# A fused state-space and expert layer: the order of work ahead of the scan, and where GpSimd's softplus steps stand in it

## The diff under test

Seven edits. (1) The two halves of the x projection write different partitions (0 to 32 and 64 to 96) of one PSUM bank in place of two banks. (2) All 33 rows of the x projection's result go to the scratch tensor, and xdt, the dt row on all partitions, comes from there by a DMA in place of a product's copy by ScalarE; the broadcast of B is six pieces with a semaphore each in place of four. (3) The idle products of PE (WARM_SOFTPLUS) stand ahead of C's transposes. (4) The input projection takes its three kinds of product one after the other, each with its own wait. (5) ScalarE's second square root stands ahead of the first half's xn_high; POOL's first w_in low part waits for the norms. (6) The diagonal matrices of D are made by POOL, not VectorE. (7) The steps of the softplus and POOL's operations for it stand at other units; the relu step comes ahead of the logarithm.

```diff
+XP_BANK = 2
+B_PIECES = ((0, 1), (1, 2), (2, 4), (4, 8), (8, 12), (12, 16))
...
+def softplus_at(u):
+    q, k = divmod(u, NS)
+    if k >= 10:
+        return q + 2, {10: (0,), 12: (1,), 14: (2, 3)}[k]
+    if q == 0:
+        return 1, {0: (0,), 2: (1, 2), 4: (3, 4), 6: (5,), 8: ()}[k]
+    return q + 1, {0: (4,), 2: (5,), 4: (), 6: (), 8: ()}[k]
+
+def b_piece(n):
+    return sum(b <= n for _, b in B_PIECES)
...
-            sp.dma_start(b_scratch, xs[0:NS, :]).then_inc(s_bw, 16)
+            sp.dma_start(b_scratch, xs[:]).then_inc(s_bw, 16)
             sp.wait_ge(s_bw, 16)
             sp.wait_ge(s_winl, 2)
-            for k in range(4):
-                if k:
-                    sp.wait_ge(s_bbc, 16 * k)
-                if k == 2:
+            for k, (a, b) in enumerate(B_PIECES):
+                if a == NS // 2:
                     sp.wait_ge(s_inp, 2 * NQ)
-                src = b_scratch[4 * k:4 * k + 4, :].rearrange("(a n) t -> a n t", a=1).to_broadcast([P, 4, TOK])
-                sp.dma_start(bbc[:, 4 * k:4 * k + 4, :], src).then_inc(s_bbc, 16)
+                src = b_scratch[a:b, :].rearrange("(a n) t -> a n t", a=1).to_broadcast([P, b - a, TOK])
+                sp.dma_start(bbc[:, a:b, :], src).then_inc(s_bbc[k], 16)
+                if a == 2:
+                    sp.dma_start(xdt[:], b_scratch[NX - 1:NX, :].to_broadcast([P, TOK])).then_inc(s_xdt, 16)
...
-                    if j == 0:
-                        pe.wait_ge(s_xnl, KD * (h + 1))
                     cols = slice(h * HALF, (h + 1) * HALF)
-                    for k in range(KD):
-                        for n, (w, r) in enumerate(((winh, xnh), (winh, xnl), (winl, xnh))):
+                    for n, (w, r) in enumerate(((winh, xnh), (winh, xnl), (winl, xnh))):
+                        for k in range(KD):
+                            if j == 0 and n == 0:
+                                pe.wait_ge(s_xnh, KD * h + k + 1)
+                            if j == 0 and n == 1:
+                                pe.wait_ge(s_xnl, KD * h + k + 1)
+                            if j == 0 and n == 2:
+                                pe.wait_ge(s_winl, 1)
...
-                    mm = nc.tensor.matmul(ps[0:NX, 2 + h, :], par[:, OFF_XP + j * NX:OFF_XP + (j + 1) * NX],
-                                          xc[:, j, h * HALF:(h + 1) * HALF], start=(j == 0), stop=(j == NQ - 1))
+                    mm = nc.tensor.matmul(ps[h * HR:h * HR + NX, XP_BANK, :], par[:, OFF_XP + j * NX:OFF_XP + (j + 1) * NX],
+                                          xc[:, j, h * HALF:(h + 1) * HALF], start=(j == 0), stop=(j == NQ - 1),
+                                          skip_group_check=True)
...
+            keep_warm(WARM_SOFTPLUS, 0, xc[:, 0, 0:HALF], HALF).then_inc(s_warm, 1)
             c_turned()
-            keep_warm(WARM_SOFTPLUS, 0, xc[:, 0, 0:HALF], HALF).then_inc(s_warm, 1)
...
             deviations_x(0)
             w_in_high(0)
+            deviations_x(1)
             act.wait_ge(s_par, 16)
             xn_high(0)
-            deviations_x(1)
...
             softplus(0)
-            nc.scalar.copy(xdt[:], pair(1)).then_inc(s_xdt, 1)
             silu_z(2)
...
-                if u // NS + 1 < NQ and u % NS < 10:
-                    softplus(u // NS + 1, ((0,), (1, 2), (3,), (4,), (5,))[u % NS // 2])
+                block_of, steps = softplus_at(u)
+                if block_of < NQ:
+                    softplus(block_of, steps)
...
                 pool.wait_ge(s_winh, g + 1)
+                if g == 0:
+                    pool.wait_ge(s_xn, NT)
...
+            for q in range(NQ):
+                last = nc.gpsimd.tensor_scalar(ddiag[:, q, :], idn[:], par[:, OFF_DP + q:OFF_DP + q + 1], None, ALU.mult)
...
-                    if q == 0 and k % 4 == 0:
-                        pool.wait_ge(s_bbc, 4 * k + 16)
-                    if q + 1 < NQ and k in (13, 14, 15):
-                        (low_bits, corrected, make_dt)[k - 13](q + 1)
+                    if q == 0:
+                        pool.wait_ge(s_bbc[b_piece(k)], 16)
+                    if q + 1 < NQ:
+                        if k == (8 if q else 10):
+                            low_bits(q + 1)
+                        if k == (10 if q else 11):
+                            corrected(q + 1)
+                        if k == (11 if q else 12):
+                            make_dt(q + 1)
+                        if k == 14:
+                            make_dtu(q + 1)
                     if q or k:
                         dbu_unit(NS * q + k)
-                if q + 1 < NQ:
-                    make_dtu(q + 1)
```

More of the change, by code:

```diff
@@ L265, in build @@
         y_d = nc.dram_tensor("expert_rows", [YROWS, D], F32, kind="Internal").ap()
-        b_scratch = nc.dram_tensor("b_scratch", [NS, TOK], F32, kind="Internal").ap()
+        b_scratch = nc.dram_tensor("b_scratch", [NX, TOK], F32, kind="Internal").ap()
         s_x = [sem(f"x_loaded{g}") for g in range(NH)]
@@ L275, in build @@
         s_bw = sem("b_rows_stored")
-        s_bbc = sem("b_broadcast")
+        s_bbc = [sem(f"b_broadcast{k}") for k in range(len(B_PIECES))]
         s_out = sem("out_stored")
@@ L513, in x_proj @@
                 for h in range(NH):
-                    mm = nc.tensor.matmul(ps[0:NX, 2 + h, :], par[:, OFF_XP + j * NX:OFF_XP + (j + 1) * NX],
-                                          xc[:, j, h * HALF:(h + 1) * HALF], start=(j == 0), stop=(j == NQ - 1))
+                    mm = nc.tensor.matmul(ps[h * HR:h * HR + NX, XP_BANK, :], par[:, OFF_XP + j * NX:OFF_XP + (j + 1) * NX],
+                                          xc[:, j, h * HALF:(h + 1) * HALF], start=(j == 0), stop=(j == NQ - 1),
+                                          skip_group_check=True)
                     if j == NQ - 1:
                         mm.then_inc(s_xp[h], 1)
-            pe.wait_ge(s_winl, 1)
+            pe.wait_ge(s_winh, 1)
             pe.wait_ge(s_par, 16)
@@ L538, in _ @@
                 pe.wait_ge(s_xs[h], 1)
+            for h in range(NH):
                 mm = nc.tensor.matmul(ps[:, 2 + h, :], selrow, xs[:, h * HALF:(h + 1) * HALF], start=True, stop=True)
@@ L930, in softplus @@
                         act.wait_ge(s_dt, q)
+                        act.wait_ge(s_xdt, 16)
                     nc.scalar.activation(sp_abs[:], row, ACT.Abs, scale=sc, bias=bi).then_inc(act_sp, 1)
@@ L938, in softplus @@
                 if 3 in steps:
+                    nc.scalar.activation(sp_relu[:], row, ACT.Relu, scale=sc, bias=bi).then_inc(act_sp, 1)
+                if 4 in steps:
                     act.wait_ge(act_sp, n + 3)
                     nc.scalar.activation(sp_abs[:], sp_w[:], ACT.Ln).then_inc(act_sp, 1)
-                if 4 in steps:
-                    nc.scalar.activation(sp_relu[:], row, ACT.Relu, scale=sc, bias=bi).then_inc(act_sp, 1)
                 if 5 in steps:
@@ L959, in _ @@
             act.wait_ge(s_xp[0], 1)
-            nc.scalar.copy(xs[:, 0:HALF], ps[0:NX, 2, :]).then_inc(s_xs[0], 1)
+            nc.scalar.copy(xs[:, 0:HALF], ps[0:NX, XP_BANK, :]).then_inc(s_xs[0], 1)
             nc.scalar.preload_act_table_set("natural_log_exp_and_others")
@@ L998, in _ @@
             act.wait_ge(s_a, 1)
-            act.wait_ge(s_xdt, 1)
             for u in range(3):
@@ L1160, in _ @@
                 pool.wait_ge(s_winh, g + 1)
+                if g == 0:
+                    pool.wait_ge(s_xn, NT)
                 nc.gpsimd.tensor_tensor(winl[:, :, rows], win[:, :, rows], winh[:, :, rows].bitcast(F32),
                                         ALU.subtract).then_inc(s_winl, 1)
+            pool.wait_ge(s_id, 16)
+            pool.wait_ge(s_par, 16)
+            for q in range(NQ):
+                last = nc.gpsimd.tensor_scalar(ddiag[:, q, :], idn[:], par[:, OFF_DP + q:OFF_DP + q + 1], None, ALU.mult)
+            last.then_inc(s_dd, 1)
             for t in range(NT):
@@ L1341, in _ @@
             xn_low(1)
-            for q in range(NQ):
-                last = nc.vector.tensor_scalar(ddiag[:, q, :], idn[:], par[:, OFF_DP + q:OFF_DP + q + 1], None, ALU.mult)
-            last.then_inc(s_dd, 1)
             for j in range(NQ):
@@ L1361, in _ @@
             dve.wait_ge(s_xp[1], 1)
-            nc.vector.tensor_copy(xs[:, HALF:TOK], ps[0:NX, 3, :]).then_inc(s_xs[1], 1)
+            nc.vector.tensor_copy(xs[:, HALF:TOK], ps[HR:HR + NX, XP_BANK, :]).then_inc(s_xs[1], 1)
             for h in range(NH):
@@ L1376, in correction @@
             def correction(q):
-                dve.wait_ge(act_sp, 4)
+                dve.wait_ge(act_sp, 3)
                 nc.vector.scalar_tensor_tensor(out=sp_exp[:], in0=sp_w[:], scalar=1.0, in1=sp_exp[:],
@@ L1381, in corrected @@
             def corrected(q):
-                dve.wait_ge(act_sp, 5)
+                dve.wait_ge(act_sp, 4)
                 dve.wait_ge(s_cor, 2 * q + 1)
@@ L1419, in _ @@
             dve.wait_ge(s_z, 2)
-            dve.wait_ge(s_xdt, 1)
```

(3 more changed lines are left out.)

## The program it belongs to

```python
x  = _layernorm(x)
xn = x * rsqrt(mean(x * x) + EPS) * norm_w
x_inner, z = split(xn @ in_proj_w.T)                # 512 + 512 columns
xc = silu(causal_conv1d(x_inner, conv_w) + conv_b)   # 4 taps
x_ssm = xc @ x_proj_w.T                              # 33 columns: B (16), C (16), one for dt
dt = softplus(x_ssm[..., -1:] * dt_w[:, 0] + dt_b)
# for each of 16 states n:  h = exp(dt * A[n]) * h + dt * xc * B[n];  y += h * C[n]
y = (y + D_param * xc) * silu(z)
out = y @ out_proj_w.T
```

## The kernel as it stood

| | before |
|---|---|
| median of 3 runs | 616.89 us (615.54 to 618.69) |
| the profiled execution, its own time | 617.05 us |
| its span in the profile | 615.2 us |
| PE busy | 548.4 us (89%) |
| DVE busy | 453.0 us (74%) |
| ACT busy | 367.8 us (60%) |
| POOL busy | 373.8 us (61%) |
| first scan instruction starts | 60.04 us |

### One profiled run, no edit

One profiled execution on the slowest core, in us unless ns is written; L12 is line 12 of the kernel. 1 busy time (PEld: TensorE's weight loads), 2 busy tenths in 40 slices (PEclk: granted clock), 3 DMA queues, 4 the chain that ended last, 5 costly groups with the idle time before them and its releaser, 6 DMA issues.

```text
span 615.2 us, 10404 instructions
## 1 busy us (share of the span) xinstructions
PE 548.4 (89%) x3239; PEld 349.8 (57%) x3239; DVE 453.0 (74%) x905; ACT 367.8 (60%) x674; POOL 373.8 (61%) x275
## 2 busy tenths in 40 slices
PE   5997899699689789999989879999999999999493
PEld 4753576376467567577679535555555554455182
DVE  6964997899699799969784345767676766676364
ACT  3665997598399567514642645666666665666112
POOL 1704879988987998320210346777777776776343
PEclk9997999899799989999995998999999999999888
DMA  6027400000000000394161494333233333333292
GB/s 213 1 73 307 176 1 0 1 0 2 1 2 1 1 1 0 102 418 188 35 218 44 145 407 154 93 107 103 88 106 105 108 96 99 104 99 94 92 427 97
DMA packets 20337, 66.25 MB, mean 108 GB/s; under 512 B 5276, under 2 KB 8778, under 8 KB 18748
## 3 DMA queue, kind: packets, MB, share of 16 engines
q1 hardware_dynamic: 10508, 42.76, 18.1%
q0 software_dynamic: 7680, 21.51, 11.4%
q10 hardware_dynamic: 2096, 1.31, 0.7%
HBM read 54.75 MB, written 12.91 MB: 110 GB/s over the span
## 4 chain that ended last, share of the span: by engine, by line
PE 50%; DVE 13%; ACT 10%; DMA 9%; POOL 9%; issue 8%; SPq 1%; DVEq 0%; POOLq 0%; ACTq 0%
PE ps L818 13%; PE ps L841 11%; DVE hs L1402 5%; PE ps L831 4%; ACT hct L991 4%; DMA yall<-expert_rows 3%; DMA xg<-token_rows,gidx 3%; POOL dbu L1178 3%; PE ps L480 3%; PE ps L572 3%; PE ps L507 3%; PE ps L805 3%; DVE hs L1408 3%; PE ps L669 2%; PE ps L711 2%
## 5 line engine op out<-in xcount | busy, mean ns | idle before, releaser
L1178 POOL TENSOR_TENSOR dbu<-dtu,bbc 128x1024 f32<-128x1024 f32 x63 | 147.0, 2359 | 38.8 <-DVE dtu L1418 22.1
L1402 DVE TENSOR_TENSOR_SCAN hs<-ps,dbu 128x1024 f32<-128x1024 f32 x64 | 143.8, 2277 | 14.4 <-POOL dbu L1178 7.3
L1122 ACT COPY second<-wexp 128x1216 f32 x80 | 96.5, 1206 | 57.0 <-PE ps L841 56.7
L1245 POOL DMA_INDIRECT expert_rows<-yb,sidx x80 | 80.8, 1009 | 50.0 <-issue 28.7
L1238 POOL DMA_INDIRECT xg<-token_rows,gidx x80 | 78.7, 984 | 53.1 <-DVE gidx L1633 20.9
L818 PE MATMUL ps<-wexp,xt 128*64 x320 | 108.8, 462 | 1.8 <-issue 1.2
L818 PE MATMUL ps<-second,xt 128*64 128x352 f32 x320 | 108.8, 462 | 0.0
L841 PE MATMUL ps<-wexp,hT 88*64 x320 | 86.5, 393 | 0.0
L841 PE MATMUL ps<-second,hT 88*64 88x256 f32 x320 | 86.4, 393 | 0.0
L982 ACT ACTIVATE ps<-dt,a_sb 128x1020 f32<-128x1020 f32 x64 | 71.1, 1141 | 25.0 <-DVE hs L1402 19.2
L991 ACT ACTIVATE hct<-ps,token_c 128x128 f32<-128x128 f32 x248 | 67.3, 386 | 25.0 <-PE ps L582 25.0
(11 more groups left out here) (221 smaller groups left out, 920.0 us busy)
## 6 DMA issues: line engine op xcount, KB each, us to landing
wexp<-w_exp SPq DMA_DIRECT2D x32, 608.0 KB, 10.6
bbc<-b_scratch SPq DMA_DIRECT2D x4, 2048.0 KB, 7.0
yall<-expert_rows SPq DMA_DIRECT2D x8, 1024.0 KB, 11.6
xg<-token_rows,gidx POOLq DMA_INDIRECT x80
expert_rows<-yb,sidx POOLq DMA_INDIRECT x80, 2.4
wraw<-w_shared SPq DMA_DIRECT2D x3, 384.0 KB, 3.6
x_sb<-x SPq DMA_DIRECT2D x2, 512.0 KB, 4.4
win<-w_in SPq DMA_DIRECT2D x2, 512.0 KB, 7.3
```

The lines of the kernel that those rows point to most:

```text
L1122: nc.scalar.copy(second[:, j % WBUF, :], wexp[:, bass.ds(at, WE)]).then_inc(s_sec, 1)
L1178: nc.gpsimd.tensor_tensor(dbu[:, u % 4, :], dtu[:, u // NS % 2, :], bbc[:, u % NS, :], ALU.mult).then_inc(s_dbu, 1)
L1245: nc.gpsimd.indirect_dma_start(y_d, bass.IndirectOffsetOnAxis(sidx[:, j % YB:j % YB + 1], 0), yb[:, j % YB, :], None, bounds_check=YROWS - ...
L1402: nc.vector.tensor_tensor_scan(hs[:, u % 4, :], pair(u % 2), dbu[:, u % 4, :], 0.0, ALU.mult, ALU.add).then_inc(s_scan, 1)
```

## Forecast, written ahead of the run

It took the chain from norms to first decay, and POOL's work in the scan's first three blocks, as the bounds. 8.5 us ahead of the scan plus 9.8 in blocks two and three, 18.3, takes 616.9 to 598.6 us, range 592 to 606.

## On the chip

New time over old: 0.968, so faster.

The changed kernel took 598.12 us (median of 4, 594.85 to 598.49) against 617.46 us (median of 4, 615.54 to 618.69) for the kernel before: ratio 0.968, 95% interval 0.964 to 0.972, 19.3 us less. The profiled execution took 598.49 us, its span is 596.6 us.

A forecast was written before the change was run, and what follows sets the result against it.

The forecast's parts named there:

- 8.5 us from the work ahead of the scan: Chain from the norms to the first decay: 9.9 us of gains, less an estimated 1.4 taken back.
- The mechanism of the prediction: In the scan: POOL's four extra operations, spread from mid-block instead of together at the boundary, leave its own 47.2 us as bound.
- 2 times 4.9: Second and third scan block: each falls from 52.1 us to POOL's own 47.2, 9.8 us in all.
- The first block: forecast 0: First scan block: still waits for its softplus, then takes the extra operations close together; nothing expected from it.
- 4.1 us upstream: Ahead of the scan: 1.8 us from x projections, 1.26 from xn_high and 1.00 from xdt's copy, beside the idle products' 5.8.
- 1.8 for the x projection in pairs: Ahead of the scan: last two x projections take 3.62 us; halves side by side in different columns save 1.8.
- 1.3 for the second square root: Ahead of the scan: the second deviation no longer stands behind the 1.26 us of xn_high.
- 1.0 for xdt's copy: Ahead of the scan: the 1.00 us copy of xdt leaves ScalarE.
- less 1.4: Ahead of the scan: estimated 1.4 us taken back, since C's transposes now follow the idle products and the table load follows them.
- the 5.8 us of the idle products: Ahead of the scan: idle products placed before C's transposes fill a hole of PE; 5.8 us go.
- Behind the scan: forecast 0: Everything that follows the scan: untouched by the change, no gain counted.
- The way to the other side: Softplus steps waiting for POOL's make_dt hold first three blocks 5 us each, boundary stall unchanged, start gives 5: 627; slower 0.02.

## Looking back

### Why the total was right and its terms were not

I had forecast 598.6 us, 8.5 us from the work ahead of the scan and 9.8 from its second and third block. Measured were 598.12 us. The total came out by luck: the start and the first block brought 2.7 and 3.3 us less than forecast, the second and third block 1.6 us and the work behind the scan 4.3 us more, and these cancelled.

**The main cause of the measured outcome** is the new place of POOL's softplus operations. Before, in each block POOL idled 2.6 us for a late softplus step and then had four extra operations close together at the block's end; VectorE's scans waited for the products queued behind them, and POOL for scans. Spread from the middle of the block, they leave POOL busy for 46.43 of 46.52 us and 45.66 of 45.74 in the second and third stretch, which took 52.19 and 51.51 before. That the spread alone does it is shown: put into the kernel before by itself it gave 46.45 and 45.74 us, and with it alone undone in the changed kernel the stretches were 52.47 and 52.21. Alone it brought the kernel to 602.71 us from 617.11, and the last scan forward by 9.5 us. The mechanism of the prediction was right and the term, 2 times 4.9, was undersized: it measured 5.7 and 5.8. I took 20 operations of 2.36 us for a block, 47.2. But when POOL is never idle its operations follow each other more closely than each is long by its record: from the first softplus operation of one block to that of the next, 121.55 to 168.08 us, it did the 20 in 46.5 us, 2.33 us each. The third stretch, at 45.7 us, holds a little less than 20, since its ends are VectorE's scans and not POOL's operations.

**The first block: forecast 0, measured 3.3 us longer.** I had said that this block still waits for its softplus, and put no price on how much longer it waits. The change moves POOL's first softplus operation of this block from ahead of product 13 to ahead of product 10, but ScalarE's last softplus step, which it needs, comes only 3.5 us earlier after the first scan (POOL starts at 25.5 us after it in place of 29.0), while three products are 7 us of POOL. POOL runs its operations in order, so it idled 5.6 us for that step in place of 2.6. From there on it did not idle any more. With the softplus moved and nothing else, POOL waited 5.6 us as well and the first stretch took 58.65 us, 2.6 more than before; with everything but that it took 56.73, 0.7 more. With ScalarE's ten softplus steps of the first block cut to 8 of 1024 columns, which leaves most of their values out, the step came 2.9 us earlier and the stretch fell from 59.34 to 55.69 us. Four of the ten are steps of the third block that the change moves into the first. They start when POOL already has its step, so at most 0.7 us of the stretch can be theirs: the longer first block is for the most part not the price of the shorter second and third. Whether a later place of POOL's operations in the first block alone would give the 3 us back was not run.

**Ahead of the scan: forecast 8.5, measured 5.8 us.** The step that failed is the one that added 4.1 us upstream (1.8 for the x projection in pairs, 1.3 for the second square root, 1.0 for xdt's copy), less 1.4, to the 5.8 us of the idle products. The start of the scan now hangs on PE: the input projection ends at 46.51 us, idle products 4.29, C's transposes 0.63, the token copy and table load, then the decay. Of all that was gained upstream only 0.5 us reached the end of the input projection, which was at 47.0 before.

The earlier square root and the products' own waits did their part: the input projection's first product started at 14.02 us in place of 15.48, and with the x projection in two banks the last x projection ended at 38.06 us in place of 39.40. But PE's new wait for both copies of the x projection's result, which the pairs need, then left it idle for 0.9 us where it had gone straight on. The x projection did run in pairs, eight matmuls in 1.91 us against 3.62, and let the last 24 matmuls of the input projection start at 39.24 us, 1.6 us earlier than with two banks. But PE had nothing to do for 0.86 and 0.91 us, its clock was granted at 1.2 GHz for 3.4 us, and the 24 matmuls took 7.26 us. With the halves put back into two banks the same 24 took 5.67 us at 2.4 GHz and the scan started at the same time, 54.23 against 54.22. That run kept the wait for both copies, 0.87 us, which two banks don't need; without it the scan might start up to 0.9 us earlier (an estimate from those 0.87 us, not run), so the pairs may even have cost time. The fall goes with the pairs: the traces of all four kernels that had them show it there, and none of the four with two banks does (granted clock from 39.0 to 46.5 us: 0.77, 0.80, 0.58 and 0.77 against 1.00 in all four). The Trainium skill's page "TensorEngine Tiling (Array Packing)", section "When to Use Tiling", has two column tiles side by side for a stationary operand of up to 64 columns; the 1.91 against 3.62 us agree.

Xdt's copy left ScalarE, but what it shortened there was the wait for silu of z (next paragraph), and the 5.8 us held that wait already.

**The idle products' place: the 5.8 us were put on the wrong edit.** From the kernel before this was a good reading: VectorE waited 7.61 us for products that started behind C's transposes. But two things held them there, their order and the late silu of z that the transposes waited for, and a third made them long: PE had idled 3.25 us, from 46.97 to 50.22, and the products took 7.18 us at a granted clock of 0.63, most of the time at 1.2 GHz. The other edits let silu of z end at 47.0 us in place of 50.2, 2.1 us by the earlier softplus and 1.0 by the copy that left ScalarE. Then little or nothing is left of the hole in either order, and the products take 4.29 us ahead of the transposes or 4.50 behind them: 2.9 of the 5.8 us are this clock. With the products behind the transposes again, the scan started at 54.66 us and the kernel took 599.02, against 598.12. What these products would bring by themselves in the kernel before was not run.

**Behind the scan: forecast 0, measured 4.3 us in the profiled pair.** The code is the same there. 2.7 us are one stage in which TensorE's clock was granted at 1.2 GHz for 17.1 us in the kernel before (23.9 us from the rank products to the first gather) and stayed at 2.4 GHz in the changed one (21.2 us). That the fall needs PE's hole of 0.7 us there is what the kernel before with four more idle products at that spot says, which fill it: 21.2 us for the stage, none of ten executions with the low mean clock of six of the 13 beside them, and 612.35 us against 616.02. By these mean clocks the fall came in some executions of the kernel before and not in others, with the same instructions; only one of them has a trace of the stage. The Trainium skill, page "TensorE: Matmul & The Clock Gate", section "Part 1: The HAM clock gate (the "warmup" mystery)", says that the gate's window runs freely and that the point at which a kernel's clock rises differs between its runs; by that, and the executions here agree, where the clock changes is partly chance. Why it came in none of the four executions of the changed kernel (mean clock 0.976 or 0.977), though that hole is still there, stays open. The same changed kernel with the softplus in its old place had the fall in its trace. The other 1.5 us, in the experts' stage, have no cause of their own: the stage took 244.0 to 247.6 us over seven traces of the same code. No run shows that these 4.3 us come from the change.

The way to the other side that I had named was that softplus steps on ScalarE wait for POOL's dt ahead of decays and hold up every block by 5 us. ScalarE did wait there once, for 0.4 us, in all three blocks. The longer first block came the other way round, from POOL waiting for ScalarE.

### What to carry to other kernels

When one engine's extra work comes in a lump behind a late release, spread it until that engine is busy all the time between two marks; its busy time over the stretch then tells that nothing more is to be had from order. But an engine that runs in order stops at an operation whose input isn't there: when an operation moves earlier, move its input earlier by as much, or price the wait. And when one edit shortens PE's work or fills its holes, read the granted clock over the matmuls behind it before adding its microseconds to others: several edits that each free the same wait are worth that wait once. A new wait that an edit needs belongs to that edit's price, and has to be taken out with it when the edit is undone as a test.

### What the runs showed of the hardware that was not expected

A hole of 0.74 us in PE's work was enough to go with a clock at 1.2 GHz for 17.1 us, in some executions of one kernel; filling it with four idle products brought 3.7 us of 616. The input projection's last 24 matmuls, the same in all, took 5.67, 7.26 and 8.28 us in three kernels, by the clock granted to them.

VectorE's first product of the scan, 128x1024 from two tiles in SBUF, took 1.23 us before the change and 3.04 us after it, when it began in the middle of one of POOL's products (timeline of the changed kernel):

```profile
51.04 3.04 DVE L1455 TENSOR_TENSOR dbu<-dtu,bbc 128x1024 f32<-128x1024 f32 x1
...
52.96 3.33 POOL L1207 TENSOR_TENSOR dbu<-dtu,bbc 128x1024 f32<-128x1024 f32 x1
```

POOL's two products ahead of these end at 53.0, and its third took 3.33 us in place of 2.35. With the idle products behind the transposes VectorE's product began at about the time of POOL's third (53.31 and 53.40) and took 1.22 us, and POOL's took 3.35. With the x projection in two banks VectorE's product began later in one of POOL's, 1.09 us behind its start (51.06 against 49.97) in place of 0.39 (51.04 against 50.65), and took 2.34 us in place of 3.04: 0.7 us less by 0.7 us less of POOL's product to wait out. The durations fit two engines of which one waits while the other's product of this kind runs. The Trainium skill, page "SBUF — State Buffer", section "SBUF: two separate sides", says that a VectorE operation with two SBUF inputs and a GpSimd operation that reads SBUF lock one port pair in turn, each for a whole instruction, while the other waits altogether; these durations agree. VectorE's ended at 54.08, just ahead of the first decay's 54.14, and so cost nothing here.
